# Last layer norm of a decoder layer in eight blocks of two tiles, normalised on ScalarE

### Which function is being tuned?

```python
def _layernorm(x, axis=-1, eps=1e-05):
    m = jnp.mean(x, axis=axis, keepdims=True)
    v = jnp.var(x, axis=axis, keepdims=True)
    return (x - m) / jnp.sqrt(v + eps)
...
    x = _layernorm(x + _L0_ffn_ref(x, ...), axis=-1)      # x is (8, 256, 512)
```

### Which lines change?

The block count goes from four to eight, so a block has two tiles. VectorE's part is cut in two: `spread` adds and measures a block, and `move` inverts its root and makes an offset of minus mean times inverse root. VectorE calls `spread` for block c + 1 ahead of `move` for block c. ScalarE calculates the root of block c + 1 ahead of normalising block c, tile by tile, as one activation with a scale and a bias for each partition.

```diff
-    NBLK = 4
+    NBLK = 8
     TPB = NT // NBLK
...
+            def normalise(c):
+                act.wait_ge(moved, c + 1)
+                for t in range(c * TPB, (c + 1) * TPB):
+                    act.activation(X[:, t], X[:, t], ACT.Identity, bias=offset[:, t:t + 1], scale=std[:, t:t + 1]).then_inc(normal, 1)
...
+            root(0)
             for c in range(NBLK):
-                root(c)
+                if c + 1 < NBLK:
+                    root(c + 1)
+                normalise(c)
...
-            def normalise(c):
+            def spread(c):
...
                 dve.tensor_scalar(std[:, cols], mv[:, cols, 1], LN_EPS, None, ALU.add).then_inc(shifted, 1)
+
+            def move(c):
+
+                cols = slice(c * TPB, (c + 1) * TPB)
                 dve.wait_ge(rooted, c + 1)
                 dve.reciprocal(std[:, cols], std[:, cols]).then_inc(inverted, 1)
                 dve.wait_ge(inverted, c + 1)
-                for t in block_tiles:
-                    dve.tensor_scalar(X[:, t], X[:, t], mv[:, t, 0:1], std[:, t:t + 1], ALU.subtract, ALU.mult).then_inc(normal, 1)
+                dve.scalar_tensor_tensor(out=offset[:, cols], in0=mv[:, cols, 0], scalar=-1.0, in1=std[:, cols], op0=ALU.mult,
+                                         op1=ALU.mult).then_inc(moved, 1)
...
+            spread(0)
             for c in range(NBLK):
-                normalise(c)
+                if c + 1 < NBLK:
+                    spread(c + 1)
+                move(c)
```

More of the change, by code:

```diff
@@ L1781, in routed_experts @@
         ident = sb("ident6", [P, P])
-        stats, mv, std = sb("stats6", [P, NT, 6]), sb("mv6", [P, NT, 2]), sb("std6", [P, NT])
+        stats, mv, std, offset = sb("stats6", [P, NT, 6]), sb("mv6", [P, NT, 2]), sb("std6", [P, NT]), sb("offset6", [P, NT])
         p_turn = ctx.enter_context(nc.psum_tensor("p_turn", [P, HK, SLOTS], F32))
@@ L1795, in routed_experts @@
         sums_landed = [sem(f"sums_landed{c}") for c in range(NBLK)]
-        stat, shifted, rooted, inverted, normal, stored = (sem(n) for n in ("stat6", "shifted6", "rooted6", "inverted6", "normal6", "stored"))
+        stat, shifted, rooted, inverted, moved, normal, stored = (sem(n) for n in ("stat6", "shifted6", "rooted6", "inverted6", "moved6", "normal6", "stored"))
         block = ctx.enter_context(nc.Block())
```

### What does the profiler show before the change?

The page is one execution under the profiler, slowest core; times in us unless marked ns, Lnnn a source line. Parts: engine busy times, 40 slices in busy tenths (PEclk is TensorE's granted clock), DMA queues, the critical chain, the costliest instruction groups (busy, mean ns, idle before and its releaser), DMA issues. The chain is left out here.

```text
span 1818.8 us, 29880 instructions
## 1 busy us (share of the span) xinstructions
PE 1609.0 (88%) x11042; PEld 1401.1 (77%) x11042; DVE 1325.2 (73%) x2309; ACT 792.2 (44%) x1170; POOL 739.2 (41%) x621
## 2 busy tenths in 40 slices
PE   7999999999899869789999987887499999999980
PEld 6988888889889757567777755666389999999970
DVE  6777777776776679678888865665777777777756
ACT  4333323333333233258888873221055555555530
POOL 5333223222322145623333351013647777777750
PEclk9999999999999979879999998998799999999995
DMA  6201001000000020000000003101289999999977
GB/s 231 82 1 36 24 1 35 24 1 1 1 1 1 1 67 21 6 7 2 1 25 2 25 13 132 47 24 47 96 261 281 283 282 280 279 287 273 283 160 280
DMA packets 63591, 177.43 MB, mean 98 GB/s; under 512 B 6240, under 2 KB 20704, under 8 KB 55904
## 3 DMA queue, kind: packets, MB, share of 16 engines
q1 hardware_dynamic: 42400, 126.31, 19.5%
q0 software_dynamic: 21056, 49.30, 12.7%
HBM read 133.64 MB, written 41.94 MB: 97 GB/s over the span
## 5 line engine op out<-in xcount | busy, mean ns | idle before, releaser
L1039 DVE TENSOR_REDUCE top<-banks 128x2 f32<-128x512 f32 x256 | 164.8, 686 | 31.8 <-PE banks L1123 29.0
L228 POOL TENSOR_TENSOR ql<-feat,qh 128x512 fp32r<-128x512 f32 x64 | 93.1, 1454 | 212.4 <-ACT qh L295 212.4
L995 ACT ACTIVATE probs<-banks 128x512 f32<-128x512 f32 x256 | 150.1, 603 | 42.0 <-PE banks L1131 41.2
L1845 POOL DMA_INDIRECT sums_first<-result,target x47 | 109.2, 2324 | 102.7 <-DVE result L1922 87.4
L443 PE MATMUL banks<-xl,wh 128*128 128x256 f32 x512 | 148.9, 291 | 0.0
L443 PE MATMUL banks<-xh,wl 128*128 128x256 f32 x512 | 145.7, 285 | 0.0
L443 PE MATMUL banks<-xh,wh 128*128 128x256 f32 x512 | 145.5, 284 | 0.0
L1905 DVE TENSOR_TENSOR gu_l<-Q,gu_h 128x2048 fp32r<-128x2048 f32 x47 | 107.6, 2290 | 35.5 <-ACT gu_h L1864 35.5
L1131 PE MATMUL banks<-qT,kT 128*128 128x256 f32 x512 | 115.5, 308 | 17.8 <-ACT probs L995 17.8
L1864 ACT CAST gu_h<-Q 128x2048 fp32r<-128x2048 f32 x47 | 89.4, 1902 | 84.1 <-DMA Q<-in_w_gu 83.9
L224 POOL TENSOR_TENSOR kvs<-ykv,kvs 128x512 fp32r<-128x512 f32 x32 | 38.3, 1196 | 199.8 <-ACT kvs L282 199.8
(11 more groups left out here) (343 smaller groups left out, 5294.7 us busy)
## 6 DMA issues: line engine op xcount, KB each, us to landing
Q<-in_w_gu SPq DMA_DIRECT2D x47, 1024.0 KB, 8.5
Q<-in_w_down SPq DMA_DIRECT2D x47, 512.0 KB, 6.0
w_raw<-in_w_qkv SPq DMA_DIRECT2D x12, 512.0 KB, 5.7
sums_second<-x2l SPq DMA_DIRECT2D x1, 4352.0 KB, 13.7
x_raw<-in_x_cols SPq DMA_DIRECT2D x8, 512.0 KB, 4.7
wo_raw<-in_w_attn_out SPq DMA_DIRECT2D x4, 1024.0 KB, 7.2
X<-in_x_tok SPq DMA_DIRECT2D x1, 4096.0 KB, 14.7
x_rows<-X SPq DMA_DIRECT2D x4, 1024.0 KB, 4.3
```

The costliest lines, as they stand in the source:

```text
L228: pool.tensor_tensor(ql[:, 2 * i:2 * i + 2], feat[:, 2 * i:2 * i + 2], qh[:, 2 * i:2 * i + 2].bitcast(F32), ALU.subtract).then_inc(q_lo, 1)
L995: act.activation(probs[h][:, :, :], p_shift[h % 2], ACT.Exp).then_inc(exped, 1)
L1039: dve.tensor_reduce(top[n % 2][:, :, h], p_raw[h % 2], AX.X, ALU.max).then_inc(maxed, 1)
L1845: pool.indirect_dma_start(sums[u], bass.IndirectOffsetOnAxis(target[:, c:c + 1], 0), result[j % 2][:, u], None, compute_op=ALU.add).then_i ...
```

### What were the times without the change?

| what | us |
|---|---|
| median of three runs (lowest, highest) | 1824.43 (1822.21, 1825.07) |
| the profiled execution's own time | 1820.72 |
| its span in the profile | 1818.8 |
| first load of the sums issued | 1774.94 |
| first add of the last norm starts on VectorE | 1783.27 |
| last VectorE instruction (L1943) ends | 1814.58 |

### Did it help?

About level: a run takes 0.4% less time than it did.

| what | before | after |
|---|---|---|
| median of nine runs, us (lowest, highest) | 1824.23 (1821.58, 1826.9) | 1816.97 (1813.16, 1820.29) |
| ratio of the times, 95% interval | | 0.996 (0.9947 to 0.9972) |
| the profiled execution's own time, us | 1820.72 | 1818.31 |
| its span, us | 1818.8 | 1816.5 |
| first load of the sums issued, us | 1774.94 | 1779.94 |

The change takes 7.3 us off the median, 0.4%. The two profiled spans differ by 2.3 us only, since the last stage began 5 us later in the execution after. The seven profiled executions of this study begin it between 1774.9 and 1779.9 us, and a kernel that differs from the one after in its last stores only began it at 1775.49, so the later start need not come from the change. So the stage is read by itself: it is 7.3 us shorter, as the median is.

The account below looks back on a forecast made before the run. VectorE was taken to bound the last stretch. Minus 5.7 (VectorE), 2.7 (first block) and 1.2 (last store), plus 1.8 us (ScalarE), made minus 7.8, kept at 7.2: 1817.2 us, range 1814 to 1821.5.

Parts of the forecast that it names:

- VectorE sets the end, not the transfers: Last stretch, after the sums land: VectorE sets the end at 7.80 us a block without data waits; DMA engines have slack late.
- VectorE's part: VectorE's blocks in the last stretch: eight of about 3.2 us take 25.6 us instead of 31.3, minus 5.7 us.
- The first add: Start of the last stretch: the first block is half as large and lands about 2.7 us earlier, at 387 GB/s.
- The last store: End of the kernel: the last store is half as large, which takes off 1.2 us.
- ScalarE behind VectorE: At the end ScalarE adds two tiles of about 0.62 us and part of the block before, plus 1.8 us.
- The allowance of 0.6 us: Loads and stores share the DMA engines earlier: of the summed 7.8 us gain 7.2 is kept, though they hardly bind.
- The way to no gain: ScalarE swaps tables between root and normalisation: about 4.1 us a block, 33 us in all, time about 1825 us; given little chance.

### Why was the prediction right?

The forecast was 1817.2 us, and 1816.97 was measured. The main cause of the gain is that VectorE, whose chain of instructions paces the last stage, no longer normalises in it, while blocks of half the size shorten what comes before and behind that chain. The stage took 43.9 us before and 36.6 after. With the normalisation put back on VectorE, and eight blocks and measuring one block ahead kept, it took 40.9 us; with four blocks put back instead, 41.0. So the two parts weigh about the same, 4.3 and 4.4 us.

That forecast and median agree within 0.2 us is partly luck. The interval of the ratio spans a gain of 5.1 to 9.7 us, and errors of the forecast's terms cancelled, as told below.

- **VectorE sets the end, not the transfers.** This held, though the DMA engines ran full, at 388 to 417 GB/s, in the windows from 1799 to 1811 us of the kernel after. They had caught up then: from 1811 to 1813 us they moved 59 GB/s, while ScalarE was busy all the time with the tiles that the last store waited for. With only half of every store the stage was 36.1 us, 0.45 us shorter, where 2.1 MB less at about 400 GB/s would have given 5 us to a chain of transfers (an estimate from these rates). But the margin is small: VectorE's part ended at 1810.48 us, at about the time when the DMA engines caught up, so a much faster VectorE would probably meet the transfers next; no run here shows that.
- **VectorE's part, forecast 5.7 us shorter.** It is 5.8 us shorter: 31.3 us from the first add, 25.5 after. A block of two tiles was sized at 3.2 us and takes 3.15.
- **The first add, forecast 2.7 us earlier.** It came 3.3 us earlier after the first load's issue, 5.03 us instead of 8.33. What makes the 0.6 us more is not shown.
- **The last store, forecast 1.2 us shorter.** It is 1.1 us shorter, 3.10 us from the last normalised tile to the end, instead of 4.22.
- **ScalarE behind VectorE, forecast at 1.8 us.** This is the step that failed in size: it is 2.9 us. The forecast took 0.62 us a tile, the time of a ScalarE cast without scale or bias operands, and only part of the block before. A tile takes 0.81 us alone and 0.70 in a row ((2.92 - 0.81) / 3), and all of the last block but one is still to do, not a part of it, since VectorE measures the last block before it hands ScalarE the offset of the block ahead of it. Without measuring ahead ScalarE's last piece was 1.52 us, for two tiles; with blocks of four tiles and measuring ahead it was 5.74, for eight.
- **The allowance of 0.6 us for loads and stores that share the DMA engines.** The terms added up to 7.8 us, and 0.6 was kept back for this. Such a wait is not in the trace: VectorE waited for data once behind its first block, 0.39 us, and the first store was issued 6 us later. The forecast lay so near because this allowance and the earlier first add made up for ScalarE's part: -3.3 - 5.8 + 2.9 - 1.1 is -7.3 us.
- **The way to no gain, a function table swapped twice in each block.** Two loads of 1.28 us in each block would have cost all of the gain. It did not occur: the one table load of the stretch stands at 1764.95 us, before the stage.

The Trainium skill's page "ScalarE: Activation LUTs" states in "What ACT_TABLE_LOAD costs" that an activation with a bias for each partition takes about 280 ns + 0.833 ns for each element, that a further operand of this kind adds about 93 ns, and that activations in a row overlap by about 93 ns. For 512 elements, scale and bias, that is an estimate of 0.80 us alone and 0.71 in a row; the trace agrees, with 0.81 and 0.70. The same page, in "Table sets: the hidden batching unit", says that cheap functions such as identity lie in every set; the trace agrees in so far as sixteen identities among eight square roots led to no load.

Neither half of the change would have done. Eight blocks alone left the time where it was, 1822.8 us, a ratio to before of 1.0 (0.9989 to 1.0011), because each block brings its own wait for the root and its own small instructions: VectorE's part grew from 31.3 to 35.0 us. ScalarE's normalising with four blocks took 1819.21 us, a ratio of 0.9985 (0.9975 to 0.9995), since the first add was as late as before and ScalarE had eight tiles left at the end. Together they take 7.3 us off the stage; the blocks alone take off 0.8 us, and ScalarE's normalising alone 2.9. Measuring ahead is the smallest part: without it the stage is 1.3 us longer by the trace, and the time is 1817.26 us, which the runs do not tell from 1816.97. It is worth more where VectorE normalises itself: in eight blocks, the stage is 40.9 us with it and 43.0 without.

### What carries over to other kernels?

Split a closing stage into the time to the first piece of work, the spacing of the blocks on the engine that paces them, what other engines still owe when it stops, and the last store; finer blocks shorten the outer terms and add their fixed costs to the pacing one, so they pay once the waits and an engine's share of the work have left that one. A DMA share of 1.0 beside a full engine does not tell which of the two sets the end: halve one and look. Work one block ahead hides a wait in every block, but the last two blocks then come to the next engine together.

### What did the runs show that was not expected?

Costs for a smaller block are not half of a larger one's. In the kernel with eight blocks and nothing else of the change, two tiles cost VectorE 4.36 us, 0.46 more than half of the 7.80 us of four. The adds and the statistics do halve in its chain (1.20 and 1.21 us for two tiles, 2.40 and 2.39 for four). The stretch from the epsilon add over ScalarE's root to the start of the normalisation does not: 0.63 us for two tiles and 0.66 for four, which alone is 0.3 of the 0.46. Two aggregations take 0.26 us where four take 0.39.

Moving the normalisation also makes it dearer by itself: 16 tiles keep ScalarE busy for 12.0 us (804 ns each) and kept VectorE busy for 7.7 us (542 ns each). The busy times are smaller than 16 such pieces, because pieces in a row overlap. It pays because ScalarE had room: from 1787 to 1815 us it was busy for 0.8 of 28 us before the change, and for 13.7 of 28 in the kernel after.
